# Late batches scattered by lowest choice first, and four of six choices' rows loaded at counts, in a post-norm mixer and mixture-of-experts layer

## The chip, the cores and the metric

The kernel runs on one core of one Trainium2 chip. Times are device microseconds of one execution. The engines are named as in the profile: PE (TensorE), DVE (VectorE), ACT (ScalarE), POOL (GpSimd) and SP (SyncE, which here only issues DMAs and waits).

## The reference

1024 tokens of width 256 (4 sequences of 256) go through a layer with two halves, each followed by a layer norm:

```
proj = x @ w_in.T; q, k, v, a, g = split(proj, 5)         # 16 heads of 16
q = q * rsqrt(mean(q*q)); k = tanh(k); a = clip(sigmoid(a + 2), 0.6, 0.9995)
state_t = a_t * state_(t-1) + k_t * v_t                    # a scan along the sequence
y = sigmoid(g) * q * state + (1 - sigmoid(g)) * v
x1 = layernorm(x + y @ w_out.T)

probs = softmax(x1 @ gate_w.T)                             # 64 experts, the top 6 of each token
routed = sum over the 6 chosen of weight * w2_e @ silu(w1_e @ x1)
shared = (silu(x1 @ g_s.T) * (x1 @ u_s.T)) @ down.T
out = layernorm(x1 + routed + shared)
```

Only the 6 chosen experts of a token count, so the kernel computes just those: each expert has 128 slots, and a token's row is copied to a slot of each expert that it chose.

## The kernel before, in words

**Batches and tiles.** The tokens are 4 batches of 2 tiles of 128 tokens (`TT` = 8 tiles, `TB` = 2 to a batch). Attention, norm, choice of experts and slots are done batch by batch; the shared expert's products fill TensorE's gaps.

**Scatter.** `place(b)` on DVE makes, for every token of batch b, its six slots in the order of the expert's number: choice k = 0 is the token's lowest expert, k = 5 its highest. The value kept for a choice is `TOP - slot`, so that a larger value is a lower slot. POOL then issues `spread(t, k)`, one indirect DMA for each tile and choice, 48 in all, that writes the 128 token rows of a tile to their slots in DRAM (`slot_rows`). For the first three batches the order is tile by tile; for the last batch it is choice by choice, with a semaphore for each choice (`last_scattered`).

**Rows and experts.** The experts are done two at a time, a "pair" j being experts 2j and 2j+1, 32 pairs. SP's `load_rows(j)` brings the rows of a pair into a ring of four pairs (`xg`). Because choices are sorted, experts 0 and 1 can only be the first or second choice of any token, so `load_rows(0)` waits for the last batch's choices 0 and 1, `load_rows(1)` for 2 and 3, and `load_rows(2)` for 4 and 5, which is the whole scatter. PE turns the rows (`turn_x`), multiplies by the first weights (`up_first`, `up_rest`) and by the second (`down_first`, `down_rest`), in the order of `GROUPS`: pair 0, pair 1, then two pairs at a time. DVE's `keep_x` copies the turned rows out of PSUM, `look` finds the weights and the destinations of the rows, ACT's `silu` and `weigh_y` finish an expert's output, and POOL's `put_rows(e)` issues one indirect DMA for each of the 64 experts that writes its 128 output rows to `part_rows`, a DRAM array with one plane of 1024 rows for each choice. Each put raises one of 8 semaphores, `put[e % 8]`. The weights of 10 pairs are loaded ahead, in a ring of 12.

**The end.** The six planes of `part_rows` (1 MB each) are loaded and added to `base` (the shared expert's output and the residual), then comes the last layer norm. SP loads plane k when all puts that may hold a choice k have landed. For k = 0 and 1 (`EARLY` = 2) it is a count worked out from the data: the highest slot of a k-th choice tells the last expert that matters. ACT raises `landed` by one for each put it has seen land, in `weigh_y(e)` for put e - 8, and for the last eight puts in a loop after `weigh_y(63)`. SP waits for `landed` to reach the count. For k = 2 to 5 it waits for the put of expert 58 + k and those before it. Plane 5 is loaded into the buffer of plane 0, after the first add, in two halves. DVE adds plane after plane (line 1130), then the last one in four pieces (line 1136) with the statistics of the norm behind each.

## Time and profile before

| | us |
|---|---|
| median of 3 runs (lowest, highest) | 254.36 (253.09, 254.99) |
| the profiled execution's own time | 254.31 |
| its span, first to last instruction | 252.5 |
| PE busy | 200.7 |
| POOL busy | 127.2 |
| DVE busy | 121.4 |
| ACT busy | 97.8 |

Times in the trace count from the start of the span. The chain that ended last goes through PE and DVE in the attention, through POOL's scatter from 44.6 to 107.5, through PE's expert products from 113.3 to 207.8 (and, off that chain, on to 220.3), then through POOL's puts, the loads of the planes and DVE's adds. A row of the timeline gives start, duration, engine, line, operation, output and input, count, and in brackets the idle time of the engine before it and who ended it. SPq is the DMA queue of SP: its rows are the issue of a transfer, not the transfer.

### The profile page before, as it was taken

The page shows a single profiled execution, that of the slowest core. Times are in us where ns is not written, and L with a number is a line of the kernel's source. Part 1 is how long each engine was busy: PE and PEld are TensorE (multiplying, and loading weights), DVE is VectorE, ACT ScalarE, POOL GpSimd, SP SyncE. Part 2 cuts the span into 40 slices and gives each one's busy share as a digit, 9 for nine tenths or more (in the row PEclk, how much of TensorE's full clock was granted, in tenths as well). Part 3 has the DMA queues.
Part 4 walks back from the last instruction along what each step waited for, and adds up shares of the span by engine and source line. Part 5 has one row for each costly group of instructions (what it writes and reads, how often), then busy time and mean ns, then how long its engine had stood idle before and what let it go on. Part 6 is the DMA issues. An engine that isn't in the chain of part 4 may idle for free.

```text
span 252.5 us, 4062 instructions
## 1 busy us (share of the span) xinstructions
PE 200.7 (79%) x1365; PEld 163.7 (65%) x1365; DVE 121.4 (48%) x374; ACT 97.8 (39%) x198; POOL 127.2 (50%) x123
## 2 busy tenths in 40 slices
PE   2999998896989995449999999999999999800000
PEld 2876786685868884327888888888888877500000
DVE  1436899999993623123433233333333214413784
ACT  2253698568486210001233333333333453500224
POOL 4052033777877777710335566666655567881000
PEclk9999999999999999677999999999999999965555
DMA  6999999999734333666699999999999562619804
GB/s 241 378 433 421 428 416 377 400 408 412 307 136 140 136 136 140 188 228 210 205 389 358 375 394 390 400 392 379 401 393 385 216 229 77 233 50 362 328 27 144
DMA packets 30215, 73.62 MB, mean 292 GB/s; under 512 B 4600, under 2 KB 15466, under 8 KB 28528
## 3 DMA queue, kind: packets, MB, share of 16 engines
q1 hardware_dynamic: 24240, 57.71, 60.9%
q0 software_dynamic: 5376, 14.56, 15.4%
q10 hardware_dynamic: 576, 1.05, 1.1%
q8 instruction: 13, 0.21, 0.3%
q14 instruction: 10, 0.08, 0.1%
HBM read 46.70 MB, written 28.70 MB: 299 GB/s over the span
## 4 chain that ended last, share of the span: by engine, by line
PE 47%; POOL 23%; issue 10%; DMA 10%; DVE 6%; ACT 2%; ACTq 0%; POOLq 0%; DVEq 0%; SPq 0%
POOL slot_rows L345 19%; PE bank L798 10%; PE bank L812 10%; PE bank L567 7%; PE bank L783 6%; PE bank L818 6%; PE bank L805 6%; DMA part_rows<-shared_mem,rid 4%; POOL part_rows L364 3%; DMA xtok<-part_rows 2%; DMA xT<-x_t 2%; DVE bst L1138 1%; DMA xg<-slot_rows 1%; DMA slot_rows<-x,slot 1%; DVE base L1136 1%
## 5 line engine op out<-in xcount | busy, mean ns | idle before, releaser
L364 POOL DMA_INDIRECT part_rows<-shared_mem,rid x64 | 66.0, 1031 | 53.6 <-ACT shared_mem L519 38.7
L345 POOL DMA_INDIRECT slot_rows<-x,slot x48 | 49.5, 1032 | 18.7 <-issue 14.3
L1100 DVE COPY shared_mem<-bank 128x512 f32<-128x512 f32 x32 | 22.0, 688 | 73.8 <-PE bank L783 73.8
L511 ACT ACTIVATE shared_mem<-bank 128x384 f32<-128x384 f32 x32 | 15.0, 490 | 85.0 <-PE bank L805 85.0
L567 PE MATMUL bank<-xT,win 128*128 128x256 f32 x160 | 38.1, 394 | 4.7 <-DMA xT<-x_t 4.7
L567 PEld LDWEIGHTS bank<-xT,win 128*128 128x128 f32 x160 | 30.9, 197 | 10.2 <-DMA xT<-x_t 4.7
L783 PE MATMUL bank<-cst,xg 128*128 128x128 f32 x128 | 20.0, 298 | 9.1 <-DMA xg<-slot_rows 9.1
L519 ACT ACTIVATE shared_mem<-bank,wts 128x256 f32<-128x256 f32 x64 | 25.4, 474 | 3.7 <-PE bank L818 1.6
L798 PE MATMUL bank<-shared_mem,w1s 128*128 128x128 f32 x192 | 25.8, 289 | 0.9 <-DVE shared_mem L1100 0.9
L798 PEld LDWEIGHTS bank<-shared_mem,w1s 128*128 128x128 f32 x192 | 24.3, 204 | 1.6 <-issue 1.6
L783 PEld LDWEIGHTS bank<-cst,xg 128*128 128x128 f32 x128 | 14.6, 149 | 15.7 <-DMA xg<-slot_rows 10.4
L666 PE MATMUL bank<-x1T,guw 128*128 128x256 f32 (+1 forms) x96 | 23.0, 384 | 1.5 <-ACT shared_mem L407 0.8
L812 PE MATMUL bank<-w2s,shared_mem 128*128 128x256 f32 x96 | 23.4, 381 | 0.0
L666 PEld LDWEIGHTS bank<-x1T,guw 128*128 128x128 f32 (+1 forms) x96 | 16.7, 181 | 5.5 <-issue 2.6
L812 PEld LDWEIGHTS bank<-w2s,shared_mem 128*128 128x128 f32 x96 | 17.3, 193 | 2.1 <-issue 0.4
L818 PE MATMUL bank<-w2s,shared_mem 48*128 48x256 f32 x96 | 14.4, 409 | 0.0
L805 PE MATMUL bank<-shared_mem,w1s 128*48 128x128 f32 x192 | 14.0, 284 | 0.0
L805 PEld LDWEIGHTS bank<-shared_mem,w1s 128*48 128x48 f32 x192 | 10.0, 125 | 4.9 <-issue 4.9
L337 POOL TENSOR_TENSOR shared_mem<-shared_mem 128x512 f32<-128x512 f32 x2 | 2.9, 1468 | 20.2 <-ACT shared_mem L424 11.0
L684 PE MATMUL bank<-downw,hsh 128*128 128x256 f32 (+1 forms) x48 | 11.1, 380 | 0.0
L818 PEld LDWEIGHTS bank<-w2s,shared_mem 48*128 48x128 f32 x96 | 8.0, 185 | 3.3 <-issue 2.9
L684 PEld LDWEIGHTS bank<-downw,hsh 128*128 128x128 f32 (+1 forms) x48 | 9.0, 190 | 1.3
(140 smaller groups left out, 263.5 us busy)
## 6 DMA issues: line engine op xcount, KB each, us to landing
slot_rows<-xg SPq DMA_DIRECT2D x1, 10752.0 KB, 33.7
xg<-slot_rows SPq DMA_DIRECT2D x32, 336.0 KB, 6.2
w2s<-w SPq DMA_DIRECT2D x24, 384.0 KB, 8.1
w1s<-w SPq DMA_DIRECT2D x24, 352.0 KB, 7.3
hsh<-w SPq DMA_DIRECT2D x4, 384.0 KB, 7.2
hsh<-w SPq DMA_DIRECT2D x4, 352.0 KB, 5.6
win<-w_in SPq DMA_DIRECT2D x5, 256.0 KB, 6.8
xT<-x_t ACTq DMA_DIRECT2D x4, 256.0 KB, 5.5
```

Of the source, the lines that this page charges most:

```text
L345: nc.gpsimd.indirect_dma_start(rows_dram, bass.IndirectOffsetOnAxis(ap=slot[:, n:n + 1], axis=0), x1[:, t, :], None, bounds_check=last_slo ...
L364: nc.gpsimd.indirect_dma_start(part_dram, bass.IndirectOffsetOnAxis(ap=rid[:, e:e + 1], axis=0), ysb[:, e % U, :], None, bounds_check=last ...
L519: nc.scalar.activation(ysb[:, e % U, :], bank[4 + e % 4][:, 0:D], ACT.Copy, scale=wts[:, e:e + 1]).then_inc(y_copied, 1)
L567: last = mm(out[:, c2 * S:(c2 + 1) * S], win[:, kind, c, c2 * P:(c2 + 1) * P], xT[:, b, c, :], start=(c == 0), stop=(c == DC - 1))
L666: last = mm(bank[1 + 2 * part + u % 2][0:m, 0:t1 - t0], guw[:, c, col:col + m], x1T[:, c, t0:t1], start=(c == 0), stop=(c == DC - 1))
L684: last = mm(bank[6 + t % 2][:, 0:D], hsh[0:m, n, t * P:(t + 1) * P], downw[0:m, n, :], start=(n == 0), stop=(n == 2))
L783: last = tp(bank[j % 2][:, i * D + c * P:i * D + (c + 1) * P], xg[:, (2 * j + i) % U, c * P:(c + 1) * P], ident)
L798: mm(bank[2 + j % 2][:, i * P:(i + 1) * P], w1r[j % WP][:, w:w + IA], xgT[:, j % UP, i * D + c * P:i * D + (c + 1) * P], start=(c == 0), s ...
L805: last = mm(bank[2 + j % 2][i * ODD:i * ODD + IB, 2 * P:3 * P], w1r[j % WP][:, w + IA:w + I], xgT[:, j % UP, i * D + c * P:i * D + (c + 1) ...
L812: mm(bank[4 + (2 * j + i) % 4][:, 0:D], hT[:, j % UP, i * P:(i + 1) * P], w2r[j % WP][:, i * D:(i + 1) * D], start=True, stop=False)
L818: last = mm(bank[4 + (2 * j + i) % 4][:, 0:D], hT[r, j % UP, 2 * P:3 * P], w2r[j % WP][r, 2 * D:3 * D], start=False, stop=True)
L1100: v.tensor_copy(xgT[:, j % UP, :], bank[j % 2][:, 0:2 * D]).then_inc(xt_copied, 1)
```

## The change

Three things are changed.

1. **Scatter order and waits of the rows.** The last two batches (tiles 4 to 7) count as late. POOL still scatters tiles 0 to 3 first (24 DMAs). Then come tile 4's six choices, tile 5's choices 0 to 3, then (after the last batch's slots are ready) choices 0 to 3 of tiles 6 and 7, choice by choice, and at the end choices 4 and 5 of tiles 5, 6 and 7. Every choice of a late tile raises `late_scattered[k]`, 4 tiles to a choice. SP's `wait_late(j)` waits ahead of `load_rows(0)` for all of choices 0 and 1; ahead of pairs 1, 2, 4 and 6 for choices 2 to 5 (2 and 3 for pair 1) up to a number read from a word of four fields; ahead of pair 10 for everything. A field holds 64 (all four tiles) where some late token's k-th choice falls in an expert that is loaded before the next checked pair, and 16 (one tile) where none does.
2. **Where the numbers come from.** `find_ends` on DVE takes, right after `place(3)`, the lowest value of each choice over all tokens and the highest over the late ones; PE turns them; `count_ends` makes the four-field words (`near_n`) and the counts for the planes (`far_n`). Before, only the lowest value was taken, later, and its result came after the last products of the shared expert.
3. **The end.** `EARLY` is 4: planes 0 to 3 are loaded at counts. Plane 5 has a buffer of its own. Planes 0, 1 and 2 are added by PE: a product with the identity, accumulated into four PSUM banks. DVE starts no add before POOL has issued the last put (`put_issued`); it adds plane 3, then the four banks, then plane 4, then plane 5 in four pieces as before.

```diff
-EARLY = 2
+LATE = 2
+LATE_ONE, LATE_ALL = 16, 16 * (B - LATE) * TB
+NEAR = [1, 2, 4, 6]
+NEAR_END = 10
+FIELD = 7
+EARLY = 4
+ON_PE = 3
...
-        parts.append(parts[0])
+        parts.append(x1[:].rearrange("p t w -> p (t w)")[:, 0:TD])
...
-            sp.wait_ge(scattered, 16 * (TT - TB) * K)
+            need = {}
+            def load_need(k):
+                lowest = sum(LATE_ONE << FIELD * g for g in range(len(NEAR)))
+                word = sp.value_load(near_n[8 + k:9 + k, 0:1], min_val=lowest, max_val=lowest * (LATE_ALL // LATE_ONE))
+                for g in range(len(NEAR)):
+                    need[k, g] = sp.to_reg((word >> FIELD * g) & ((1 << FIELD) - 1))
+            def wait_late(j):
+                if j == 0:
+                    sp.wait_ge(near_known, 1)
+                    load_need(2)
+                    load_need(3)
+                    sp.wait_ge(scattered, 16 * LATE * TB * K)
+                    for k in range(2):
+                        sp.wait_ge(late_scattered[k], LATE_ALL)
+                if j == 2:
+                    load_need(4)
+                    load_need(5)
+                if j in NEAR:
+                    for k in range(2, min(2 * j + 2, K)):
+                        sp.wait_ge(late_scattered[k], need[k, NEAR.index(j)])
+                if j == NEAR_END:
+                    for k in range(2, K):
+                        sp.wait_ge(late_scattered[k], LATE_ALL)
             for j in range(UP):
-                if 2 * j < K:
-                    for k in range(2 * j, 2 * j + 2):
-                        sp.wait_ge(last_scattered[k], 16 * TB)
+                wait_late(j)
                 load_rows(j)
...
+            far_e = [sp.value_load(far_n[k:k + 1, 0:1], min_val=1, max_val=E) for k in range(EARLY)]
             for k in range(K):
                 if k < EARLY:
-                    sp.wait_ge(landed, sp.value_load(far_n[k:k + 1, 0:1], min_val=1, max_val=E))
+                    sp.wait_ge(landed, far_e[k])
...
-                if k == K - 1:
-                    sp.wait_ge(parts_used, 1)
...
-            for t in range(TT - TB):
+            for t in range(LATE * TB):
                 pool.wait_ge(slot_ready, t // TB + 1)
                 for k in range(K):
                     spread(t, k, scattered)
+            LOW = 4
+            pool.wait_ge(slot_ready, LATE + 1)
+            for k in range(K):
+                spread_late(LATE * TB, k)
+            for k in range(LOW):
+                spread_late(LATE * TB + 1, k)
             pool.wait_ge(slot_ready, B)
-            for k in range(K):
+            for k in range(LOW):
                 for t in range(TT - TB, TT):
-                    spread(t, k, last_scattered[k])
+                    spread_late(t, k)
+            for k in range(LOW, K):
+                for t in range(LATE * TB + 1, TT):
+                    spread_late(t, k)
...
+            pool.sem_inc(put_issued, 1)
...
+            pe.wait_ge(silu_ready, E // 2)
+            for k in range(ON_PE):
+                pe.wait_ge(parts_loaded[k], 16)
+                for q in range(TT // TB):
+                    last = mm(bank[q][:], ident, parts[k][:, q * 512:(q + 1) * 512], start=(k == 0), stop=(k == ON_PE - 1))
+                    if k == ON_PE - 1:
+                        last.then_inc(sum_ready, 1)
...
+            def find_ends():
+                values = x1[:, :, XV:XV + 8].rearrange("p t k -> p k t")
+                link(v.tensor_reduce(ends[:, 0:8], values, AX_X, ALU.min))
+                link(v.tensor_scalar(ends[:, 0:8], ends[:, 0:8], -1.0, None, ALU.mult))
+                v.tensor_reduce(ends[:, 8:16], values[:, :, LATE * TB:TT], AX_X, ALU.max).then_inc(ends_ready, 1)
+            def count_ends():
+                dve.wait_ge(ends_turned, 1)
+                link(v.tensor_reduce(end[:], bank[0][0:16, 0:P], AX_X, ALU.max))
+                link(v.scalar_tensor_tensor(near_c[:], cst[0:16, C_NEAR:C_NEAR + len(NEAR)], end[:],
+                                            cst[0:16, C_FIELD:C_FIELD + len(NEAR)], ALU.is_le, ALU.mult))
+                link(v.tensor_reduce(near_s[:], near_c[:], AX_X, ALU.add))
+                v.tensor_scalar(near_n[:], near_s[:], float(sum(LATE_ONE << FIELD * g for g in range(len(NEAR)))), None,
+                                ALU.add).then_inc(near_known, 1)
+                link(v.tensor_scalar(far_c[:], end[:], 1.0 / P, TOP / P + 0.505, ALU.mult, ALU.add))
+                v.tensor_scalar(far_n[:], far_c[:], float(E), None, ALU.min).then_inc(far_known, 1)
...
-            for k in range(K - 1):
+            dve.wait_ge(put_issued, 1)
+            for n, k in enumerate(range(ON_PE, K - 1)):
                 dve.wait_ge(parts_loaded[k], 16)
                 v.tensor_tensor(flat, flat, parts[k], ALU.add).then_inc(parts_used, 1)
-                dve.wait_ge(parts_used, k + 1)
+                dve.wait_ge(parts_used, n + 1)
+                if n == 0:
+                    for q in range(TT // TB):
+                        dve.wait_ge(sum_ready, q + 1)
+                        c = slice(q * 512, (q + 1) * 512)
+                        ins = v.tensor_tensor(flat[:, c], flat[:, c], bank[q][:], ALU.add)
+                    link(ins)
```

SP around the first four `load_rows`, before (the DMAs `xg<-slot_rows` are the row loads of pairs 0, 1, 2, 3; `w` are weights):

```order
L261 DMA win<-w 128x704
L262 DMA win<-w 128x768
L266 DMA xg<-slot_rows 128x2x336 [waits last_scattered1,last_scattered0,scattered]
L266 DMA xg<-slot_rows 128x2x336 [waits last_scattered3,last_scattered2]
L266 DMA xg<-slot_rows 128x2x336 [waits last_scattered5,last_scattered4]
L266 DMA xg<-slot_rows 128x2x336
```

The same place of the change (TENSOR_LOAD reads a word from SBUF into a register, REGISTER_ALU takes the fields out):

```order
L300 TENSOR_LOAD near_n [waits near_known]
L300 ISA x2
L302 REGISTER_ALU x7
L300 TENSOR_LOAD near_n
L300 ISA x2
L302 REGISTER_ALU x7
L288 DMA xg<-slot_rows 128x2x336 [waits late_scattered1,late_scattered0,scattered]
L288 DMA xg<-slot_rows 128x2x336 [waits late_scattered3,late_scattered2]
L300 TENSOR_LOAD near_n
L300 ISA x2
L302 REGISTER_ALU x6
```

Two words are read ahead of pair 0's rows, and two more stand between pair 1's rows and pair 2's.

DVE after the last batch's slots, in the change (L1056 is the last instruction of `place(3)`, L1061 to L1063 are `find_ends`, L1067 to L1075 `count_ends`, `hsh` and `base` are the shared expert's):

```order
L1056 TENSOR_SCALAR slot<-x 128x12 [waits dstep]
L1061 TENSOR_REDUCE ends<-x 128x8
L1062 TENSOR_SCALAR ends<-ends 128x8 [waits dstep]
L1063 TENSOR_REDUCE ends<-x 128x8 [waits dstep]
L1082 TENSOR_TENSOR hsh<-sg,bank 128x256 [waits sh_silu_ready,sh_gu_ready]
L1087 TENSOR_TENSOR base<-x,bank 128x256 [waits sh_y_ready]
L1082 TENSOR_TENSOR hsh<-sg,bank 96x256 [waits sh_silu_ready,sh_gu_ready]
L1067 TENSOR_REDUCE end<-bank 16x1 [waits ends_turned]
L1069 SCALAR_TENSOR_TENSOR near_c<-cst,end 16x4 [waits dstep]
L1071 TENSOR_REDUCE near_s<-near_c 16x1 [waits dstep]
L1072 TENSOR_SCALAR near_n<-near_s 16x1 [waits dstep]
L1074 TENSOR_SCALAR far_c<-end 16x1
```

Before, the three operations of `hsh` and `base` followed the slots directly, and the reduction of the ends stood behind `shared_h(11)`.

DVE's adds at the end, before, and then in the change:

```order
L1130 TENSOR_TENSOR base<-base,xtok 128x2048 [waits parts_loaded0]
L1130 TENSOR_TENSOR base<-base,xT 128x2048 [waits parts_loaded1,parts_used]
L1130 TENSOR_TENSOR base<-base,win 128x2048 [waits parts_loaded2,parts_used]
L1130 TENSOR_TENSOR base<-base,hsh 128x2048 [waits parts_loaded3,parts_used]
L1130 TENSOR_TENSOR base<-base,shared_mem 128x2048 [waits parts_loaded4,parts_used]
L1136 TENSOR_TENSOR base<-base,xtok 128x512 [waits parts_loaded5,parts_used]
```

```order
L1218 TENSOR_TENSOR base<-base,hsh 128x2048 [waits parts_loaded3,put_issued]
L1224 TENSOR_TENSOR base<-base,bank 128x512 [waits sum_ready,parts_used]
L1224 TENSOR_TENSOR base<-base,bank 128x512 [waits sum_ready] x3
L1218 TENSOR_TENSOR base<-base,shared_mem 128x2048 [waits parts_loaded4,dstep]
L1230 TENSOR_TENSOR base<-base,x 128x512 [waits parts_loaded5,parts_used]
```

Five whole adds ahead of the last plane have become two whole adds and four of a PSUM bank, and the first of them waits for the last put's issue.

## Rows read from the trace of the kernel before

**Rows 1.** The chain that ended last, between scatter and products: start, duration, what

```profile
107.49 2.58 DMA slot_rows<-x,slot
110.14 3.08 DMA xg<-slot_rows
```

**Rows 2.** Timeline of POOL and SP between 97 and 106

```profile
97.28 0.97 POOL L345 DMA_INDIRECT slot_rows<-x,slot  x1 [0.30 <-issue]
99.83 0.97 POOL L345 DMA_INDIRECT slot_rows<-x,slot  x1 [0.30 <-issue]
99.91 0.38 SPq L266 DMA_DIRECT2D xg<-slot_rows  x1
...
105.04 0.37 SPq L266 DMA_DIRECT2D xg<-slot_rows  x1
```

**Rows 3.** Timeline of PE from the shared expert's end to pairs 2 and 3

```profile
97.62 0.40 PE L774 MATMUL bank<-mask,ones 128*128 128x64 bf16 x8
...
103.60 1.12 PE L783 MATMUL bank<-cst,xg 128*128 128x128 f32 x4 [5.58 <-DMA xg<-slot_rows]
...
105.59 2.05 PE L798 MATMUL bank<-shared_mem,w1s 128*128 128x128 f32 x8 [0.88 <-DVE shared_mem L1100]
...
108.59 1.12 PE L783 MATMUL bank<-cst,xg 128*128 128x128 f32 x4
...
113.26 2.02 PE L783 MATMUL bank<-cst,xg 128*128 128x128 f32 x8 [3.55 <-DMA xg<-slot_rows]
```

**Rows 4.** Busy by stretch: engines in order PE, PEld, DVE, ACT, POOL; PEclk, DMA share, GB/s

```profile
114.00:116.00 2.00, 2.00 (x10) 1.84 (x10) 1.70 (x10) 0.00 (x0) 0.00 (x0) 0.50 0.74 260
```

**Rows 5.** Timeline of DVE: the last slots, and the reduction of the ends

```profile
83.74 0.46 DVE L986 TENSOR_SCALAR slot<-x 128x12 uint32<-128x12 f32 x1
...
92.86 0.25 DVE L1068 TENSOR_REDUCE far<-x 128x8 f32<-128x64 f32 x1
```

**Rows 6.** PE's waits from 113.3 to 220.3, and the stretch 126 to 200 as rows 4

```profile
PE bank L783 <- DMA xg<-slot_rows: 3.6, 1, 3.6
...
126.00:200.00 74.00, 74.00 (x627) 62.45 (x626) 24.63 (x117) 27.44 (x66) 42.30 (x44) 1.00 1.02 381
```

**Rows 7.** Timeline of POOL, DVE and ACT at the end of the puts

```profile
213.98 2.29 DVE L1130 TENSOR_TENSOR base<-base,xtok 128x2048 f32<-128x2048 f32 x1 [0.82 <-issue]
...
214.41 2.71 POOL L364 DMA_INDIRECT part_rows<-shared_mem,rid  x1 [0.30 <-issue]
...
219.80 2.29 DVE L1130 TENSOR_TENSOR base<-base,xT 128x2048 f32<-128x2048 f32 x1 [3.53 <-DMA xT<-part_rows]
219.97 2.96 POOL L364 DMA_INDIRECT part_rows<-shared_mem,rid  x1 [0.30 <-issue]
220.31 0.84 ACT L519 ACTIVATE shared_mem<-bank,wts 128x256 f32<-128x256 f32 x2 [0.94 <-PE bank L818]
...
227.07 0.97 POOL L364 DMA_INDIRECT part_rows<-shared_mem,rid  x1 [0.30 <-DMA part_rows<-shared_mem,rid]
```

**Rows 8.** Timeline of SP's plane loads, then two issues with median us to landing

```profile
202.40 0.34 SPq L317 DMA_DIRECT2D xtok<-part_rows  x1
214.80 0.33 SPq L317 DMA_DIRECT2D xT<-part_rows  x1
226.69 0.32 SPq L317 DMA_DIRECT2D win<-part_rows  x1
...
233.87 0.80 SPq L317 DMA_DIRECT2D xtok<-part_rows  x2
...
win<-part_rows SPq DMA_DIRECT2D x1, 1024.0 KB, 4.8
hsh<-part_rows SPq DMA_DIRECT2D x1, 1024.0 KB, 7.2
```

**Rows 9.** The chain at its start, and DVE's first piece of the last plane (timeline)

```profile
4.67 12.11 PE bank L567 x48
...
240.25 0.69 DVE L1136 TENSOR_TENSOR base<-base,xtok 128x512 f32<-128x512 f32 x1 [1.12 <-DMA xtok<-part_rows]
```

More of the change, by code:

```diff
@@ L145, in build @@
         meta = sb("meta", [1, 1], I32)
-        far = sb("far", [P, 8])
-        far_c = sb("far_c", [8, 1])
-        far_n = sb("far_n", [8, 1], I32)
+        ends = sb("ends", [P, 16])
+        end = sb("end", [16, 1])
+        far_c = sb("far_c", [16, 1])
+        far_n = sb("far_n", [16, 1], I32)
+        near_c = sb("near_c", [16, len(NEAR)])
+        near_s = sb("near_s", [16, 1])
+        near_n = sb("near_n", [16, 1], I32)
         over_w = sb("over_w", [P, TT, E])
@@ L197, in build @@
         scattered = sem("scattered")
-        last_scattered = [sem(f"last_scattered{k}") for k in range(6)]
+        late_scattered = [sem(f"late_scattered{k}") for k in range(6)]
         sh_gu_ready = sem("sh_gu_ready")
@@ L760, in _ @@
             shared_down(1)
+            pe.wait_ge(rank_used, B)
+            pe.wait_ge(ends_ready, 1)
+            tp(bank[0][0:16, 0:P], ends[:], ident).then_inc(ends_turned, 1)
             shared_both(9)
@@ L769, in _ @@
             shared_down(7)
-            pe.wait_ge(far_ready, 1)
-            tp(bank[5][0:8, P:2 * P], far[:], ident)
             pe.wait_ge(rank_used, B)
@@ L1061, in _ @@
             shared_h(8)
+            count_ends()
             shared_h(9)
@@ L1174, in constants @@
     c[:, C_TWO] = 2.0
+    last = np.array(NEAR[1:] + [NEAR_END]) * 2
+    c[:, C_NEAR:C_NEAR + len(NEAR)] = TOP - P * last + 1
+    c[:, C_FIELD:C_FIELD + len(NEAR)] = [(LATE_ALL - LATE_ONE) << FIELD * g for g in range(len(NEAR))]
     c[:, C_EPS] = LN_EPS
```

20 lines of the change are left out of this document (14 added, 6 removed).

## The prediction

> **What bounds the kernel now.** I read the chain of waits first, for the two places where it leaves the arithmetic. The first is the scatter: the last of 48 indirect DMAs starts at 107.49 and lands 2.6 us later, the rows of pair 2 are asked for at 110.14, and PE goes on at 113.26 [rows 1, 3]. The reader should see that nothing computes there: PE sat 5.58 us before pair 0 and 3.55 us before pair 2 [rows 3]. The scatter itself can't go faster: POOL issues one every 1.277 us, since two steps are 99.83 - 97.28 [rows 2]. From 113.26 PE works without another wait until its last product, at 220.3; its waits in that stretch sum to the 3.6 us before pair 2 [rows 6]. So whatever comes earlier at 113.26 comes earlier at 220.3, unless DMA sets the pace, which is a rival below. The second place is the end. The last put starts at 227.07, SP sees it landed at 233.87, plane 5 goes out then, and its first half is added at 240.25 [rows 7, 8, 9]. All that comes behind 240.25 (four pieces, statistics, scaling, stores; 12.25 us of the 252.5 span) is unchanged.
>
> **Data first.** Which waits remain depends on the routing. Working out the choices with the reference on its drawn inputs, and from them the formulas of `count_ends`, gives planes 0 to 3 the counts 41, 51, 59 and 61. The first two belong to the kernel before, and its loads at 202.40 and 214.80 [rows 8] are where ACT comes to experts 48 and 58, whose turn raises `landed` to 41 and 51, so these inputs are the ones that ran. For the late tokens the lowest expert of choice 2 is 4, of choice 3 it is 6, of choice 4 it is 13, of choice 5 it is 23. So pair 1 (which looks below expert 4) waits for one tile only, long landed; pair 2 (below 8) waits for all of choices 2 and 3 and for nothing more of 4 and 5; pair 6 waits for choice 4 too, which has landed by then.
>
> **Middle: scatter order.** Choice 1's last DMA was number 40 of 48 and is now number 38; choice 3's was 44 and is 42. Number 40 starts at 97.28 and pair 0's load goes out at 99.91, 2.63 later [rows 2]. Two steps less: 97.35. Its rows arrive 3.69 later (99.91 to 103.60, [rows 2, 3]): 101.0. PE has finished the shared expert at 98.02 [rows 3]. Nine small operations of DVE (find and count of the ends) now stand ahead of the shared expert's last parts. One reduction of this kind is 0.25 [rows 5], none of the nine is larger by its shape, so with gaps of 0.04 they cost at most 2.6 us; between nothing and 2.6 I take 1.5, since most are on 16 rows and few columns, and PE ends its part at 98.0 to 100.6. All of that is hidden by the rows that arrive at 101.0. The words of fields are ready some 5 us behind the last slots at 84.2 [rows 5], 8 us before SP needs them.
>
> Pair 2's load waits for number 42, which starts at 99.83 [rows 2]: out at 102.5. Two words are read by SP between pair 1's issue (97.8 to 98.2) and this. The trace has no such read on SP; the nearest is DVE's idle 0.82 before its first add, which holds one read and a branch [rows 7]. So both cost 0 to 1.7 us plus register work, against 4.3 us that are free: nothing. The rows arrive 3.1 later (110.14 to 113.26, [rows 1, 3]): 105.6. PE must have done pair 0's turn and first products and pair 1's turn by then. That took 6.1 us before (103.60 to 109.71, [rows 3]), all at the 1.2 GHz level; from 101.0 that ends at 107.1. At 2.4 GHz it would take 3.4 (half of 5.4 us of products, and 0.7 for DVE's copy) and the rows would come last. Before, the clock was low after an idle of 5.58 us, now PE is idle for 1 to 3 us; I take 106.3 for pair 2's turn, between 105.6 and 107.1. **Gain 7.0 us**, 6.1 to 7.7. Behind pair 2 the clock stood at 1.2 GHz once more [rows 4]; I leave that as it is, and if it is full instead, 1 to 1.5 us more is won.
>
> **End: the stretched puts.** Two of POOL's puts took 2.71 and 2.96 instead of 0.97 us, and each lies under one of DVE's whole adds of 2.29 and ends 0.84 us behind it [rows 7]. Behind the second one POOL never waits for ACT again: the puts run at its own step to 227.07. The change starts no add before the last put is issued, so both stretches go: 1.74 + 1.99 = **3.7 us**. The last put starts at 227.07 - 7.0 - 3.7 = 216.3; ACT's last scaling ends at 221.15 - 7.0 = 214.15 [rows 7], so POOL's step and not ACT stays the limit. The Trainium skill ("SBUF — State Buffer", Who interferes with whom) says that an add with both inputs in SBUF takes only the read side of the port pair that DVE and GpSimd share, and infers that writing DMA descriptors isn't held up by it. By that rule the puts are long for another reason and the 3.7 us stay; the overlap in the rows speaks against it, and it is a rival below.
>
> **End: planes.** Plane 2 needs 59 puts, which ACT can tell only in its loop behind the last scaling: out at 214.2. Plane 3 needs put 60, the fourth from the end: it starts at 216.3 - 3 x 1.277 = 212.5, and took 3.45 to land before (223.24 to 226.69, [rows 7, 8]): out at 215.9. Before, these planes took 4.8 and 7.2 us to land [rows 8]; plane 3 has now 1.7 us more behind plane 2, so I take 6.0: 221.9. Then DVE adds plane 3 (2.29), four banks (4 x 0.69, the piece of 512 columns in [rows 9], a bank as input being unseen in an add of this shape; 0.5 to 0.9 each), plane 4 (2.29): 229.3. PE's sum: 48 products of 256 columns took 12.11 us [rows 9], so one of 512 is 0.50, or 1.0 at 1.2 GHz. Planes 0 and 1 are done long before; plane 2 lands at 219.0 to 221.4, its four products end at 221 to 225.4, against 224.2 when DVE wants the first bank. Hidden, or 1.2 us late at the worst; only the first bank counts, so I take nothing.
>
> The other arm: the last put landed 6.8 us after its start, with three planes out within about a microsecond of it [rows 7, 8]; with two planes in flight now I keep 6.8: 223.1. Plane 5's first half then took 6.4 us (233.87 to 240.25): 229.5. It no longer waits for plane 0's add, which was long over. Both arms meet at **229.5** instead of 240.25: 10.75 us. What DVE's later adds lose, the loads hide.
>
> **Sum.** 7.0 + 3.7 = 10.7, rounded with the arms' 10.75 to 10.8 us. The profiled execution took 254.31, and the median of the runs is 254.36, the same. 254.3 - 10.8 = **243.5 us**. Own range of this case: down to 240.8 (clock full behind pair 2, 1.5; plane 3 and the last put landing a microsecond earlier, 1.2), up to 246.0 (pair 2 at 107.1, banks of 0.9, banks waiting 1.2).
>
> **Rivals.**
> - *The long puts are not the adds' doing.* For it: only two cases, and other DMAs were in flight. Against: both end 0.84 behind an add, near the 0.97 of a put by itself. The last put stays 3.7 later: 247.2. Chance 0.07.
> - *The waits by fields let nothing through earlier.* If the words came out full, or SP read them late, pair 2 would wait for the whole scatter as before, and PE would start at 113.2: 250.5. Against: values and formulas are plain. Chance 0.05.
> - *DMA is the pace of the products.* In 126 to 200 the DMA engines are busy 1.02 of the time at 381 GB/s [rows 6]. If PE's stream ran on what was loaded ahead, starting 7 us earlier would make it wait later on, for up to all of the 7.0: 250.5. Against: PE has no wait in 107 us, and weights run ten pairs ahead. Chance 0.06.
> - *Slower: early planes hold the last puts.* Planes 2 and 3 go out ahead of puts 61 to 63 now, while all planes but two went out behind them. A put among planes took 6.8 instead of 3.45 us. Before, four planes took 13.6 us (226.69 to 240.25); from 214.2 the kernel is slower only if puts and planes hold each other so that they take 26.1 us or more. At 2.3 times 13.6, 31.3 us, the last plane is there at 245.5: 259.5. Chance 0.03.
>
> **Numbers.** The forecast has 0.75, the rivals 0.21, and 0.04 is left for a time below 240.8. The range reaches to the first rival, 240.8 to 247.5, which holds 0.82; the rivals at 250.5 are left out. The runs shown scatter by 0.4% to each side, so about 1% (2.5 us) can be told from no change. Faster by more than that are the forecast, the first rival and most of the two at 250.5; where one of these two meets the first, or a clock that stays low, the gain is under 1%: 0.04 of their chance. Faster 0.93, same 0.04, slower 0.03.
>
> **What would show it.** Pair 0's rows out at about 97.4 and pair 2's at 102.5, right behind the scatter's numbers 38 and 42; PE at pair 2 by 106.3, and from there to its last product 107 us without a wait, else the third rival. Every put 0.97 us long, the last starting at 216.3; one still near 2.7 without an add over it gives the first rival. Planes out at 214.2, 215.9, about 221 and 223.1; the first piece of plane 5 at 229.5 with DVE's whole adds at 222 and 227; a wait of DVE for PE before the banks of over 1.2 us would mean that I priced PE's sum too low. The forecast falls if the last put lands much over 7 us behind its start.

## The result, and the profile after

The changed kernel takes **248.31 us** (median of 10 runs, 246.38 to 250.36) against 254.79 (10 runs) of the kernel before: ratio 0.973 with a 95% interval of 0.969 to 0.977. It is faster by 6.5 us where 10.8 were forecast, and the median lies 0.8 us above the range. A run over 1.5% above its kernel's fastest counts as slow and stays out of the ratios (two of these ten do, though the median has them), and three traces below are of such runs: all adds on VectorE held, no rare case on TensorE, and planes after the puts. The profiled execution took 249.12 us, its span 247.2.

Rows of the changed kernel's timeline (start, duration, engine, line, tiles; in brackets the idle before and what ended it), around the end of the scatter; they answer to [rows 1 to 3]:

```profile
98.18 0.40 SPq L288 DMA_DIRECT2D xg<-slot_rows  x1
...
98.69 0.46 SPq L288 DMA_DIRECT2D xg<-slot_rows  x1
...
100.69 0.97 POOL L390 DMA_INDIRECT slot_rows<-x,slot  x1 [0.31 <-issue]
...
101.84 0.63 PE L845 MATMUL bank<-cst,xg 128*128 128x128 f32 x4 [2.41 <-DMA xg<-slot_rows]
...
104.11 0.89 SPq L288 DMA_DIRECT2D xg<-slot_rows  x2
...
105.05 0.66 PE L845 MATMUL bank<-cst,xg 128*128 128x128 f32 x4
...
108.61 1.99 PE L845 MATMUL bank<-cst,xg 128*128 128x128 f32 x8 [2.90 <-DMA xg<-slot_rows]
```

The change does what it says: pair 0's rows leave at 98.18, pair 1's right behind, and pair 2's at 104.11, while POOL is still scattering. But PE still waits 2.90 us before pair 2, after 3.55 before [rows 3].

The end, in the same view; it answers to [rows 7 to 9]:

```profile
214.53 0.70 PE L880 MATMUL bank<-w2s,shared_mem 48*128 48x256 f32 x4
...
215.88 0.32 SPq L362 DMA_DIRECT2D win<-part_rows  x1
...
218.11 0.32 SPq L362 DMA_DIRECT2D hsh<-part_rows  x1
...
218.54 6.47 PE L936 MATMUL bank<-xtok,cst 128*128 128x512 f32 x8 [3.31 <-issue]
...
218.56 0.97 POOL L422 DMA_INDIRECT part_rows<-shared_mem,rid  x1 [0.30 <-issue]
...
224.84 3.60 PE L936 MATMUL bank<-xT,cst 128*128 128x512 f32 x8
...
225.90 0.80 SPq L362 DMA_DIRECT2D x<-part_rows  x2
...
226.31 2.29 DVE L1218 TENSOR_TENSOR base<-base,hsh 128x2048 f32<-128x2048 f32 x1 [18.19 <-DMA hsh<-part_rows]
...
228.28 3.60 PE L936 MATMUL bank<-win,cst 128*128 128x512 f32 x8
...
229.41 1.48 DVE L1224 TENSOR_TENSOR base<-base,bank 128x512 f32<-128x512 f32 x2 [0.80 <-PE bank L936]
...
231.05 0.69 DVE L1224 TENSOR_TENSOR base<-base,bank 128x512 f32<-128x512 f32 x1 [0.17 <-PE bank L936]
231.91 0.69 DVE L1224 TENSOR_TENSOR base<-base,bank 128x512 f32<-128x512 f32 x1 [0.17 <-PE bank L936]
232.63 2.29 DVE L1218 TENSOR_TENSOR base<-base,shared_mem 128x2048 f32<-128x2048 f32 x1
...
234.96 0.69 DVE L1230 TENSOR_TENSOR base<-base,x 128x512 f32<-128x512 f32 x1
```

The last put starts 3.33 us behind PE's last product (215.23 to 218.56; 6.8 before), and no put is stretched:

```profile
L422 POOL DMA_INDIRECT part_rows<-shared_mem,rid x64 | 62.3, 973 | 47.9 <-ACT shared_mem L578 33.6
```

(From the page's costliest groups: the mean of 64 puts is 973 ns.) Behind it, plane 3 takes 8.2 us to arrive (218.11 to 226.31) and is added; then VectorE waits for TensorE's sum, 0.80 us before the first bank and 0.17 before each of the last two, adds plane 4, and comes to the first piece of plane 5 at 234.96, 16.40 us behind the last put's start; before it was 13.18 (227.07 to 240.25).

To set traces side by side I count from the first scatter, at 44.61 before and 45.46 after; its place moves between 44.4 and 46.3 over traces whose code up to there is the same.

| | first scatter | last product | last put | last piece |
|---|---|---|---|---|
| before | 44.61 | +175.65 | +182.46 | +195.64 |
| forecast | 44.61 | +168.65 | +171.76 | +184.89 |
| changed | 45.46 | +169.77 | +173.10 | +189.50 |

The forecast misses the profiled execution by 5.6 us: 0.85 is the later start, 1.1 the middle, 0.2 the puts, 3.3 the stretch from last put to last piece, 0.1 lies outside the span. Behind the last piece it is 12.24 us, as forecast.

### The profile page after: what moved, and what is told of

Same layout as the page of the kernel before. It is cut to its first block, busy times and chain, and to the rows that moved or that the text cites. A ratio compares the mean times of both kernels' runs of the same rounds, so it can differ in the third digit from the quotient of the medians.

```text
span 247.2 us, 4170 instructions
## 1 busy us (share of the span) xinstructions
PE 212.3 (86%) x1389; PEld 167.6 (68%) x1389; DVE 118.0 (48%) x380; ACT 97.8 (40%) x198; POOL 123.5 (50%) x123
## 4 chain that ended last, share of the span: by engine, by line
PE 58%; POOL 18%; DVE 8%; issue 7%; DMA 5%; ACT 2%; ACTq 0%; SPq 0%; DVEq 0%; POOLq 0%
POOL slot_rows L390 17%; PE bank L860 11%; PE bank L874 11%; PE bank L626 7%; PE bank L880 7%; PE bank L845 7%; PE bank L867 6%; PE bank L936 5%; DMA xg<-slot_rows 2%; DMA xT<-x_t 2%; DVE bst L1232 1%; DMA slot_rows<-x,slot 1%; DVE base L1230 1%; DVE base L1218 1%; PE bank L641 1%
## 5 line engine op out<-in xcount | busy, mean ns | idle before, releaser
L422 POOL DMA_INDIRECT part_rows<-shared_mem,rid x64 | 62.3, 973 | 47.9 <-ACT shared_mem L578 33.6
L626 PE MATMUL bank<-xT,win 128*128 128x256 f32 x160 | 38.7, 398 | 5.0 <-DMA xT<-x_t 5.0
L626 PEld LDWEIGHTS bank<-xT,win 128*128 128x128 f32 x160 | 31.2, 199 | 10.8 <-DMA xT<-x_t 5.0
L860 PE MATMUL bank<-shared_mem,w1s 128*128 128x128 f32 x192 | 24.6, 280 | 0.9 <-DVE shared_mem L1186 0.9
L860 PEld LDWEIGHTS bank<-shared_mem,w1s 128*128 128x128 f32 x192 | 23.3, 196 | 1.5 <-issue 1.5
L845 PE MATMUL bank<-cst,xg 128*128 128x128 f32 x128 | 19.0, 290 | 5.3 <-DMA xg<-slot_rows 5.3
L874 PEld LDWEIGHTS bank<-w2s,shared_mem 128*128 128x128 f32 x96 | 17.1, 190 | 2.1 <-issue 0.4
L1218 DVE TENSOR_TENSOR base<-base,hsh 128x2048 f32<-128x2048 f32 x1 | 2.3, 2293 | 18.2 <-DMA hsh<-part_rows 18.2
```

The source lines that it names most:

```text
L422: nc.gpsimd.indirect_dma_start(part_dram, bass.IndirectOffsetOnAxis(ap=rid[:, e:e + 1], axis=0), ysb[:, e % U, :], None, bounds_check=last ...
L626: last = mm(out[:, c2 * S:(c2 + 1) * S], win[:, kind, c, c2 * P:(c2 + 1) * P], xT[:, b, c, :], start=(c == 0), stop=(c == DC - 1))
L845: last = tp(bank[j % 2][:, i * D + c * P:i * D + (c + 1) * P], xg[:, (2 * j + i) % U, c * P:(c + 1) * P], ident)
L860: mm(bank[2 + j % 2][:, i * P:(i + 1) * P], w1r[j % WP][:, w:w + IA], xgT[:, j % UP, i * D + c * P:i * D + (c + 1) * P], start=(c == 0), s ...
L874: mm(bank[4 + (2 * j + i) % 4][:, 0:D], hT[:, j % UP, i * P:(i + 1) * P], w2r[j % WP][:, i * D:(i + 1) * D], start=True, stop=False)
```

## The experiments

Ratios are against the kernel before, timed on the same chip. Where a diff stands it is against the changed kernel. The middle columns are from one trace of each kernel, counted from its first scatter. The last column is the time that PE's granted clock stood at 1.2 GHz in some 25 us around pairs 0 to 5.

| | us | ratio, 95% | last product | last put | last piece | us at 1.2 GHz |
|---|---|---|---|---|---|---|
| changed | 248.3 | 0.973, 0.969 to 0.977 | 169.8 | 173.1 | 189.5 | 3.4 |
| scatter part alone | 248.7 | 0.978, 0.972 to 0.984 | 169.3 | 176.1 | 188.3 | 6.8 |
| end part alone | 255.5 | 1.002, 0.998 to 1.007 | 176.0 | 179.3 | 194.2 | 17.1 |
| all adds on VectorE, held | 247.7 | 0.969, 0.962 to 0.977 | 172.9 | 178.3 | 190.1 | 13.7 |
| the same, not held | 248.0 | 0.974, 0.968 to 0.980 | 171.6 | 178.3 | 189.8 | 6.8 |
| the same, held to put 61 | 247.9 | 0.975, 0.970 to 0.981 | 169.3 | 172.7 | 189.4 | 3.4 |
| no rare case on TensorE | 247.5 | 0.970, 0.963 to 0.976 | 172.2 | 175.5 | 188.9 | 13.7 |
| two choices on TensorE | 247.5 | 0.974, 0.968 to 0.979 | 170.2 | 173.5 | 187.2 | 10.2 |
| rows in one wave | 249.4 | 0.980, 0.974 to 0.986 | 169.4 | 172.7 | 189.2 | 3.4 |
| common case first | 247.8 | 0.970, 0.966 to 0.974 | 171.4 | 174.8 | 189.3 | 6.8 |
| four choices on TensorE | 246.6 | 0.970, 0.965 to 0.974 | 168.9 | 172.2 | 185.9 | 3.4 |
| warm | 247.8 | 0.972, 0.968 to 0.976 | 169.2 | 172.5 | 189.0 | 3.4 |
| all three | 245.5 | 0.964, 0.961 to 0.967 | 168.6 | 171.9 | 185.6 | 0 |
| planes after the puts | 251.4 | none | 172.5 | 175.8 | 193.9 | 6.8 |
| pair 1 waits | 251.4 | 0.986, 0.975 to 0.996 | 172.5 | 175.9 | 192.3 | 6.8 |
| changed, again | 249.4 | 0.978, 0.959 to 0.997 | 172.3 | 175.6 | 190.9 | 13.7 |

### Which part carries the gain

The new scatter and waits, with the kernel's old end (two early planes, all adds on VectorE at once):

```diff
-EARLY = 4
...
-ON_PE = 3
+EARLY = 2
...
+ON_PE = 0
...
-            dve.wait_ge(put_issued, 1)
...
```

> The change's scatter order and waits, with the end of the kernel before (planes 2 and 3 not at counts, all adds on VectorE and not held back, plane 5 in plane 0's buffer). Theory (from the changed kernel's trace): the scatter part alone brings TensorE's last product 5.0 us forward, to about 215.3, and the end then runs as before, 32 us behind it: 5.0 us faster than before (ratio 0.980), two puts of 2.7 to 3.0 us. Rival (the forecast's own sum): 7.0 us, ratio 0.972. Second rival: the end of before loses part of it again, 3 us or less.

And the new end with the old scatter (and with POOL's order of before, not shown here):

```diff
-                    sp.wait_ge(scattered, 16 * LATE * TB * K)
...
+                    sp.wait_ge(scattered, 16 * (TT - TB) * K)
+                if j < K // 2:
+                    for k in range(2 * j, 2 * j + 2):
+                        sp.wait_ge(late_scattered[k], 16 * TB)
...
```

> The change's end with the scatter order and row waits of the kernel before. Theory: the 3.7 us of stretched puts go, but planes 2 and 3 ahead of the last puts and TensorE's late sum give nearly all of it back: 0 to 2 us faster than before (0.992 to 1.0), last piece of plane 5 begun at 238.5 to 240.2. Rival (the forecast's sum): 3.7 us faster, ratio 0.985.

The scatter part alone gives 5.6 us, two puts being 1.72 and 1.93 us too long in it; the end part alone gives nothing (1.002). It does take its 3.5 us off the puts (3.34 from last product to last put, 6.81 before), but 1.7 go again between last put and last piece (14.91, was 13.18). In the trace 1.4 are left (194.2 against 195.6), but the traced execution, 253.39, is the fastest of eleven with a median of 255.45, and the times show no gain. So of the two terms of the sum one holds in the main, and the other brings nothing that can be measured by itself.

### Do VectorE's adds stretch the puts?

All five adds on VectorE, behind `put_issued` as in the change, and then without that wait:

```diff
-ON_PE = 3
+ON_PE = 0
```

> The changed kernel with planes 0 to 4 all added by VectorE, still from the last put's issue on; TensorE adds nothing. Theory (TensorE's sum is late): VectorE's idle stretch from 219.5 to 226.3 takes planes 0 and 1, then 2, 3 and 4; the last plane's landing at 232.3 becomes the bound, 2 to 2.6 us faster than the changed kernel (about 246 against 248.3, ratio to before about 0.965). Rival (VectorE is the bound and TensorE spares it work): 7 us of adds in place of 2.8, 2 us or more slower than the changed kernel.

```diff
-            dve.wait_ge(put_issued, 1)
```

> As the kernel with all adds on VectorE, but the adds of planes 0 and 1 start when their planes are there, under the puts. Theory (a whole add holds back a put's descriptors): two puts of 2.7 to 3.0 us again, last put and last landing 3.5 us later, 2 to 3.5 us slower than with the adds held back. Rival (the long puts had another cause): all puts 0.97 us and the same time or up to 1 us faster.

Timeline of the kernel without the wait, POOL and DVE (three adds start at 209.87, 215.56 and 222.46):

```profile
209.87 2.29 DVE L1217 TENSOR_TENSOR base<-base,xtok 128x2048 f32<-128x2048 f32 x1 [0.83 <-issue]
...
210.32 2.69 POOL L422 DMA_INDIRECT part_rows<-shared_mem,rid  x1 [0.30 <-issue]
```

Three adds, three long puts (2.69, 2.82, 2.76), each begun under an add, and none besides; and in the kernels whose adds all start behind the last put, no put is long. That settles the first rival: the adds do it. The Trainium skill ("SBUF — State Buffer", Who interferes with whom) infers that a tensor_tensor leaves the writing of descriptors alone; these rows measure otherwise, and the measurement decides. The same section of the Trainium skill says that an add with two inputs in SBUF contends with a GpSimd instruction that reads SBUF; a put takes its row numbers (`rid`) from there, but no run here shows whether that is the reason.

With the wait I had expected no long put. There were two (3.03 and 2.02), since the semaphore came early. Timeline of the kernel with the wait:

```profile
221.09 2.29 DVE L1218 TENSOR_TENSOR base<-base,xtok 128x2048 f32<-128x2048 f32 x1 [9.06 <-POOLq L428]
...
221.19 3.03 POOL L422 DMA_INDIRECT part_rows<-shared_mem,rid  x1 [0.30 <-issue]
```

VectorE is released at 221.09, but the last two puts start at 221.19 and 224.53: the semaphore that POOL's program raises behind its puts came two puts early. In the changed kernel that costs nothing, because its first add waits for plane 3 until 226.31. To get a real hold, the next one waits for put 61's landing:

```diff
+            dve.wait_ge(put[5], 16 * (E // U))
```

> All adds on VectorE, and the first one not before put 61 has landed (about 2 to 4 us behind its start), not merely at the count that POOL raises behind its last put. Theory (POOL's count comes two puts early, and adds then stretch these two puts by 2.1 and 1.1 us): every put is 0.97 us long, the last put starts 2 us earlier than with the count alone, and the last piece of plane 5 begins at about 232.5 where the changed kernel has 235.0: 2.4 us faster than the changed kernel, 1 to 2 us faster than all adds on VectorE with the count alone. Rival: puts as long as before, or VectorE's five whole adds (11.6 us from 221 on) end behind 234 and nothing is won.

All puts are 0.97 and the last starts at +172.7, yet nothing is won: the five whole adds start at +177.8 and run back to back up to the last piece at +189.4, so they set the end, as the rival had it. None of the three times can be told from the changed kernel's. What TensorE's sum takes off VectorE is thus worth nothing as it stands.

### Why is TensorE's sum late?

It starts 3.31 us behind PE's last product, with no wait that the trace knows ("issue"), though plane 0 is long there. Between the two stand a read of one word, a compare, and the code for the rare case of over 128 rows for an expert, jumped over. First the rare case on TensorE is left out (these inputs never enter it):

> The changed kernel without TensorE's branch and code for an expert with over 128 tokens, which these inputs don't have (left out on TensorE alone). Theory (TensorE's sum comes late because it sits 3.3 us behind its last product, where the branch is, and then runs at 1.2 GHz): the gap falls to under 1 us, the first product of the sum starts 0.3 to 1 us behind the last product, the clock stays high for plane 0, and the banks are no longer waited for: 1.2 us faster than the changed kernel. Rival (the gap has another cause, or the loads alone bound the end): gap as before, or gap gone and the same time.

Then it is kept, but the common case directly follows the branch:

```diff
...
             over = pe.value_load(meta[0:1, 0:1], min_val=0, max_val=1)
+            with pe.If(over < 1):
+                add_planes()
             with pe.If(over > 0):
...
+                add_planes()
```

> The changed kernel with TensorE's code laid out so that the sum of planes stands directly behind the branch, and the code for an expert with over 128 tokens behind that (with its own copy of the sum); nothing is left out. Theory (TensorE's 3.3 us behind its last product are the jump over the rare code, not the read of the word): gap under 1.3 us, clock still at 2.4 GHz, each product of 512 columns 0.86 us, the sum ends ahead of VectorE's first need; last piece of plane 5 13.4 us behind the last put's start instead of 16.4, 1 to 3 us faster than the changed kernel. Rival (the read of the word and the compare take the time): gap 3 us as now, same time.

Timeline of PE with the common case first:

```profile
215.95 0.70 PE L880 MATMUL bank<-w2s,shared_mem 48*128 48x256 f32 x4
216.58 3.70 PE L914 MATMUL bank<-xtok,cst 128*128 128x512 f32 x8
```

The gap is gone, and so it is without the rare case. The read and the compare are still there, so the jump is the cost. In time neither kernel is told apart from the changed one (0.970 both, against 0.973). With the common case first the last piece is 14.5 behind the last put where I had expected 13.4: VectorE waits 0.91 us for plane 4 there. What the jump does shows in the DMA queues. Of the changed kernel, in the microsecond from 215.2, where PE's last product has just ended (queue, packets, MB, share of 16 engines):

```profile
q0 software_dynamic: 65, 0.09, 25.4%
q8 instruction: 1, 0.02, 6.3%
```

A block of instructions is fetched. In each of the eight traces in which TensorE jumps and has work behind the jump, such a packet of q8 moves within a microsecond of PE's last product, and the gap is 3.05 to 3.48 us; in the four that don't jump there is none of that queue within 4 us of it, and no gap. The packet's own transfer is 1.0 us (6.3% of 16 engines for 1 us); what the other 2.3 us are, no row says. The Trainium skill ("Advanced Engine Details and Errata", Control Flow Timing) gives 108 ns for a compare and branch; here the jump over the rare case, with its packet, takes 3.3 us, and where the code follows on no gap is seen.

The idle PE also comes back at 1.2 GHz. In the profile by stretches of the changed kernel (engine sums, then PEclk, DMA share, GB/s):

```profile
220.00:221.00 1.00, 1.00 (x2) 0.34 (x1) 0.00 (x0) 0.00 (x0) 0.00 (x0) 0.50 1.22 365
226.00:227.00 1.00, 1.00 (x4) 0.39 (x3) 0.69 (x1) 0.00 (x0) 0.00 (x0) 1.00 0.90 377
```

Plane 0's four products take 6.47 us from there, mostly at 1.2 GHz, against 3.70 without the gap.

Is it this, or plane 3's landing, that sets the end? Six traces have the change's end and the jump (us; a landing is the start of what waited for it):

| | gap | plane 0's products | plane 3 landed behind the last put's start | last piece behind it |
|---|---|---|---|---|
| changed | 3.31 | 6.47 | 7.75 | 16.40 |
| changed, again | 3.24 | 5.37 | 6.78 | 15.23 |
| end part alone | 3.15 | 5.14 | 7.21 | 14.91 |
| rows in one wave | 3.13 | 6.72 | 6.84 | 16.48 |
| warm | 3.48 | 6.34 | 8.30 | 16.44 |
| pair 1 waits | 3.32 | 6.50 | 6.92 | 16.44 |

Gap and plane 0 plus 6.62 us give the last column in every row (6.63 once), while plane 3's landing swings by 1.5 us and leaves no mark in it. So with three planes on TensorE and the jump, TensorE's sum sets the end. Without the gap the loads set it: plane 3 landed 6.25 behind the last put in the kernel without the rare case, and the last piece came 7.17 behind that, at 13.42.

Fewer and more choices for TensorE:

```diff
-ON_PE = 3
+ON_PE = 2
```

> The changed kernel with planes 0 and 1 on TensorE and 2, 3 and 4 on VectorE. Theory (VectorE idles from the last put to plane 3, and waits for TensorE after it): plane 2 is added in the idle stretch, the sum of two planes ends 3.5 us earlier, the last piece begins 1.2 us earlier: 1.2 us faster than the changed kernel. Rival (VectorE's adds are the bound): 2.3 us slower.

> As the kernel with the sum directly behind the branch, with plane 3 on TensorE too, and VectorE adding the four banks first, then plane 4, then plane 5. Theory (VectorE's chain from plane 3's landing is the bound: 2.3 + 2.5 + 2.3 us): the chain becomes 3.4 us of products with the banks' adds under them and plane 4, so the last piece begins where plane 5's first half lands, 0.5 to 1 us earlier than with three planes on TensorE. Rival (the last plane's landing is the bound already): same time as with three planes.

Two on TensorE: the last piece is 13.63 behind the last put instead of 16.40. Four, with the common case first and VectorE adding the banks and then plane 4: 13.69. Both traces agree that TensorE's sum is late in the changed kernel; in time, neither is told apart from it by its interval.

### What holds the planes and the last put?

```diff
+                if k == 2:
+                    for u in range(U):
+                        sp.wait_ge(put[u], 16 * (E // U))
```

> The changed kernel with planes 2 to 5 not loaded before all 64 puts have landed. Theory (the last put takes 7.3 us to land because 2 MB of planes are in flight with it, and plane 3 takes 8.2 us because puts and plane 2 are): the last put lands 2.3 to 3.5 us behind its start, and then 4 MB follow: the last piece begins about 13.6 us after that, 16.5 to 17 us behind the last put's start, about as late as now. Rival (the puts take 6 to 7 us by themselves at the end): the landing stays at 6 us or more and the kernel is 3 us slower.

Timeline of POOL and SP:

```profile
221.09 0.97 POOL L425 DMA_INDIRECT part_rows<-shared_mem,rid  x1 [0.30 <-issue]
...
224.11 0.32 SPq L365 DMA_DIRECT2D win<-part_rows  x1
```

With no plane in flight the last put is seen landed 3.0 us behind its start, 7.3 in the changed kernel (218.56 to 225.90): the megabytes of planes 2 and 3 hold it for 4.3. (In the twelve traces with both planes in flight and no add over the last put, it took 5.9 to 8.1.) The loads are then all late, and the last piece comes 18.1 behind the last put, after 15.2 and 16.4 in the two traces of the changed kernel. So by the traces early planes cost the put 4.3 us and still pay; its two runs (253.31 and 249.39) aren't told apart from the two of the changed kernel beside them (251.16 and 247.59). The forecast's rival "early planes hold the last puts" had this mechanism, but put the last piece 16 us later.

### Why does pair 2 start late?

Pairs 3 to 5 are asked for right behind pair 2. Here pairs 4 and 5 wait until pair 3's rows have come:

```diff
+                if j == UP:
+                    sp.wait_ge(xg_ready[UP - 1], 16)
```

> The changed kernel with the load of pair 4's rows held until pair 3's have landed. Theory (pair 2's rows take 4.5 us instead of 3.1, because those of pairs 3, 4 and 5 and the last scatters are in flight with them): pair 2's rows land in at most 3.8 us and TensorE goes on at pair 2 0.7 to 1.4 us earlier, the whole kernel 0.7 to 1.4 us faster. Rival (it is the scatters that share the engines, or pair 3's rows alone): rows 2 as slow as now, same time.

Pair 2's products then start 3.7 instead of 4.5 us behind its issue (row below, PE), the turn is at +62.5 instead of +63.15, and the kernel isn't faster (0.980, against 0.973). Nor can the 3.7 be put down to the edit: in the other traces with the new scatter order the same stretch is 3.3 to 4.8 us, 3.3 with the common case first.

```profile
107.86 1.98 PE L847 MATMUL bank<-cst,xg 128*128 128x128 f32 x8 [2.28 <-DMA xg<-slot_rows]
```

The other neighbours are pairs 0 and 1. Here pair 1 waits until all of choices 2 and 3 have landed:

```diff
+                if j == 1:
+                    for k in (2, 3):
+                        sp.wait_ge(late_scattered[k], LATE_ALL)
```

> The changed kernel with pair 1's rows not loaded before choices 2 and 3 of the late tiles have landed, as if its fields were full. Theory (the loads of pairs 0 and 1 slow the scatters in flight, so that choice 3's last DMA is seen landed 3.4 us behind its start instead of 2.6): pair 2's rows go out 0.3 to 0.8 us earlier, but pair 1's 5 us later, in one wave with them; TensorE goes on at pair 2 0 to 1 us later than now. Rival: the landing takes 3.4 us all the same.

```profile
102.59 0.37 SPq L288 DMA_DIRECT2D xg<-slot_rows  x1
...
105.83 0.36 SPq L288 DMA_DIRECT2D xg<-slot_rows  x1
```

(Timeline of SP: pairs 1 and 2.) Choice 3's last scatter, started at 99.64, is seen 2.95 later, close to the 2.63 I used, instead of 3.42. In the fourteen other traces with the new order, pair 2's issue is 3.30 to 4.88 behind that scatter's start, and 2.95 lies below all of them. That speaks for pair 1's load slowing the scatter, on one trace. But I had expected pair 2 right behind, and it came at 105.83. SP's two word reads with their field work stand between, 2.87 us (102.96 to 105.83), against my bound of 1.7. In the changed kernel they fit: 98.69 + 0.46 + 2.9 = 102.0, before 104.11. The Trainium skill ("DMA: Bandwidth & Descriptors", Latency and other measured facts) puts the floor of one such load at about 600 ns; that is below the 1.4 us each here, with the shifts and masks.

### How much is the clock?

Two unused products of 512 columns on PE ahead of pairs 0 and 2, so that it idles less:

```diff
+                if j in (0, 2):
+                    for _ in range(2 if j == 0 else 2):
+                        mm(bank[4][:], ident, x1T[:, 0, 0:512], start=True, stop=True)
```

> The changed kernel with two products of 512 columns, whose result nobody uses, ahead of pair 0's and of pair 2's rows on TensorE. Theory (the clock that falls during the waits for rows makes the gain of the scatter part swing between profiles: last product 169.3 to 172.9 us behind the first scatter): no fall to 1.2 GHz between 98 and 118, last product at 168.5 to 169.5 behind the first scatter, on average 1 to 2 us faster than the changed kernel. Rival (the rows' landing decides, not the clock): turns as before, time the same within 0.5 us.

The clock fell all the same for 3.4 us, and the time isn't told apart from the changed kernel's. Then these with the common case first and four choices on TensorE:

> All three together: the unused products, four planes on TensorE, the sum directly behind the branch. Theory: the gains add, 2.5 to 4.5 us faster than the changed kernel (about 244 to 246 us, ratio to before about 0.960). Rival: the end is bound by the last put's landing and the load behind it, so that only the clock's share is left, 1 us.

This is the best version: **245.5 us**, ratio 0.964 (0.961 to 0.967), its interval below the changed kernel's. Timeline of its end:

```profile
223.83 3.60 PE L917 MATMUL bank<-hsh,cst 128*128 128x512 f32 x8
...
228.19 2.29 DVE L1230 TENSOR_TENSOR base<-base,shared_mem 128x2048 f32<-128x2048 f32 x1
...
230.51 0.69 DVE L1236 TENSOR_TENSOR base<-base,x 128x512 f32<-128x512 f32 x1
```

TensorE's last plane is done at 227.4, and VectorE has one whole add left. This trace has no stretch at 1.2 GHz between pairs 0 and 5. How much of the gain beside the kernel with four choices is the warm products' and how much chance, one trace doesn't tell.

Last, the changed kernel once more:

> The changed kernel once more, for a second trace. If the landing times of pair 2's rows and TensorE's clock behind them swing by themselves, pair 2's turn and the last product, counted from the first scatter, differ from 63.15 and 169.77 us by 1 us or more; the end behind the last put (16.4 us) stays within 0.5 us.

By stretches, as above (PE, PEld, DVE, ACT, POOL, PEclk, DMA share, GB/s), of the second trace of it, and then of the first:

```profile
104.00:108.00 4.00, 4.00 (x20) 3.05 (x20) 0.91 (x8) 0.49 (x1) 3.08 (x4) 0.50 0.66 195
108.00:112.00 4.00, 2.06 (x9) 1.62 (x9) 2.13 (x8) 0.00 (x0) 1.68 (x2) 0.50 1.00 357
```

```profile
104.00:108.00 4.00, 1.70 (x17) 1.16 (x16) 0.95 (x6) 0.49 (x1) 3.08 (x4) 1.00 0.82 215
108.00:112.00 4.00, 3.39 (x17) 3.24 (x18) 2.14 (x10) 0.00 (x0) 1.02 (x2) 0.57 0.92 345
```

The same program, once at 1.2 GHz from pair 0's products to pair 1's and once at 2.4, and its last product at +172.3 and +169.8. The second execution, 251.16 us, is longer than each of the first ten. The end behind the last put was 15.2 instead of 16.4, further off than I had expected (plane 0's products took 5.37, not 6.47). So single traces of this kernel differ by 2.5 us in the middle. The clock is a part of it, but its time alone doesn't order the traces: the last product is at 168.6 with none at 1.2 GHz, 168.9 to 169.8 with 3.4 us, 169.3 to 172.5 with 6.8, 170.2 with 10.2, and 172.2 to 172.9 with 13.7. Kernels with the same code up to there span 168.9 to 172.9, so a smaller difference between two last products shows nothing of an edit.

## Why the forecast was wrong

**What held.** The counts 59 and 61 and the waits by fields: pair 0's rows at 98.18 are 97.35 plus the later start of 0.85, pair 1's waited for nothing, pair 2's for number 42 alone. DVE's nine operations stayed hidden (PE's shared part ends 0.6 us later, under the wait for rows). From pair 2 to the last product PE had no wait (106.6 us; 107 forecast). The puts: every one 0.97.

**"The rows arrive 3.1 later", and number 40's "2.63 later" used again for number 42.** Both durations were read where less was in flight: the 2.63 before the first rows were asked for, the 3.1 behind the end of the scatter. Now, pair 2's issue came 3.42 behind its scatter's start (100.69 to 104.11) and its rows 4.5 behind that (108.61). By stretches, the DMA engines were full at that time (share 0.97 and 1.02):

```profile
106.00:108.00 2.00, 0.00 (x0) 0.00 (x0) 0.43 (x1) 0.00 (x0) 1.69 (x2) 1.00 0.97 282
108.00:110.00 2.00, 1.39 (x7) 1.24 (x8) 0.24 (x1) 0.00 (x0) 1.02 (x2) 0.53 1.02 372
```

Pair 2's turn is 1.5 us later than forecast, counted from the first scatter; 0.4 of it comes back before the last product, and the gain was 5.9 instead of 7.0 us. That four loads and the scatter would now run together could be read from the order of the code.

**"Plane 3 ... I take 6.0" and "I keep 6.8".** Plane 3 took 8.2, the last put 7.3. Plane 3 landed 7.75 behind the last put's start instead of 5.6. Along VectorE's chain that is 2.1 of the 3.3 us, but it is not what decided: by itself it would have put the last piece at 7.75 + 7.17 = 14.9 behind the last put, and TensorE's sum came later than that.

**"PE's sum ... Hidden ... I take nothing".** This is the step that failed at the end. "Planes 0 and 1 are done long before" was wrong: PE came to plane 0 only at 218.54, behind its last product and the jump, so three planes stood in a row where I had counted one. The price of a product was half of what it is: 0.86 us at 2.4 GHz (banks 2 and 3 are ready at 231.05 and 231.91), where I had 0.50. "x48" in [rows 9] counts each f32 product twice, as "x8" above stands for four products. With the gap of 3.31 us, which no row of before could show as there was no work behind it, and the low clock after it (6.47 for plane 0), the sum ran late. It alone accounts for the whole 3.3 us of the stretch: 3.31 + 6.47 + 6.62 = 16.40, whenever plane 3 lands. On VectorE it shows as waits of only 0.80, 0.17 and 0.17 us, because plane 3 was late as well. The prediction's own sign for this, a wait of over 1.2 us before the banks, was met in two other traces (1.80 with rows in one wave, 1.68 where pair 1 waits), not in this one.

**The range** was too narrow: for the end it had, upward, banks of 0.9 and 1.2 us for a late sum, nothing for a late plane or put, and the end missed by 3.3; it had nothing for the place of the first scatter (0.85 here). For the middle it had 0.8 upward, and the two traces of the changed kernel differ by 2.5 there. In the trace of before the clock stood low for 10.3 us in that stretch; I had no second one to see how far it changes from execution to execution.

**Left open.** What 2.3 of the 3.3 us of the jump are; whether the end's parts in the changed kernel are worth anything on top of the scatter part, since 0.973 and 0.978 overlap; why plane 3 takes 6.3 to 8.6 us to land in these traces; and what chooses the clock's level around pair 0 from one execution to the next.

## What to carry to other kernels

Price a transfer that is moved among others by rows in which as much is in flight, not by the quiet place where it stood: here 3.1 became 4.5, and 6.0 became 8.2. Where an engine has work behind a branch, put the common case right behind the branch, before the rare one's code: on TensorE a gap of 3.3 us went with it. And when work is moved to an engine, ask when that engine comes to it, and by what path: 3.5 us taken off the puts brought nothing by themselves, and 1.7 of them were seen to go again, because TensorE's sum came late.

## What the runs showed of the hardware

- An indirect DMA that POOL issues under a whole f32 add of VectorE from SBUF (2.29 us) takes POOL 2.02 to 3.03 us instead of 0.97.
- In one trace, a semaphore raised in POOL's program behind its indirect DMAs came two of them early (221.09, with puts at 221.19 and 224.53).
- A jump over the rare case's code costs TensorE 3.05 to 3.48 us (eight traces), with one instruction packet on the DMA engines; there is no gap if the code follows on (four traces).
- An indirect DMA of 128 rows of 1 KB is seen landed in 3.0 us with nothing beside it, in 5.9 to 8.1 with two loads of 1 MB in flight (twelve traces; 7.3 in the changed kernel).
